# An xLSTM layer with a two-of-eight expert network: more and earlier lists of expert tiles, weights split two a step, constants waited for one by one

### What is the reference?

```python
def _parallel_stabilized(qh, kh, vh, ig, fg):
    log_fg = jax.nn.log_sigmoid(fg)
    cs = jnp.cumsum(log_fg, axis=2)
    ltr = jnp.tril(jnp.ones((qh.shape[2], qh.shape[2]), dtype=bool))
    log_fg_mat = jnp.where(ltr, cs - jnp.swapaxes(cs, 2, 3), -jnp.inf)
    log_D = log_fg_mat + jnp.swapaxes(ig, 2, 3)
    max_log_D = jnp.max(log_D, axis=-1, keepdims=True)
    D = jnp.exp(log_D - max_log_D)
    qk = jnp.einsum('bhsd,bhtd->bhst', qh, kh) / jnp.sqrt(jnp.float32(DH))
    C = qk * D
    normalizer = jnp.maximum(jnp.abs(jnp.sum(C, axis=-1, keepdims=True)), jnp.exp(-max_log_D))
    return jnp.einsum('bhst,bhtd->bhsd', C / (normalizer + EPS), vh)
...
def _L0_ffn_ref(x, router_w, w1, w2):
    xf = x.reshape(-1, C)
    probs = jax.nn.softmax(jnp.einsum('nc,ec->ne', xf, router_w), axis=-1)
    top_w, top_i = jax.lax.top_k(probs, TOP_K)
    top_w = top_w / jnp.sum(top_w, axis=-1, keepdims=True)
    comb = jnp.einsum('nk,nke->ne', top_w, jax.nn.one_hot(top_i, E, dtype=xf.dtype))
    h = jax.nn.gelu(jnp.einsum('nc,ech->enh', xf, w1), approximate=False)
    y = jnp.einsum('enh,ehc->enc', h, w2)
    return jnp.einsum('ne,enc->nc', comb, y).reshape(B, T, C)
x = x + _L0_xattn_ref(_layernorm(x), ctx, ctx, igate, igate_bias, fgate, fgate_bias, outnorm_scale)
x = x + _L0_ffn_ref(_layernorm(x), router_w, w1, w2)
```

### What does the change do?

The first list comes after step 4, from the first three groups (17 tiles), with further lists after the steps 6, 8 and 9 (16, 16 and 22 tiles). Step 6 takes three tiles. The steps 1 and 3 split two experts each, so that all are split by step 3; the next expert's load is issued ahead of a store; VectorE does the low part of a step's first expert earlier in the step. ScalarE and TensorE no longer wait for all four constant loads at the start. Some operations of ScalarE, VectorE and TensorE change their place within a step.

```diff
-SPLIT = {-1: (0,), 0: (1, 2), 1: (3,), 2: (4,), 3: (5,), 4: (6,), 5: (7,)}
-BEATS = {7: 8, 8: 8, 9: 8}
-STAGES = {5: (0, 25), 9: (25, TILES)}
+SPLIT = {-1: (0,), 0: (1, 2), 1: (3, 4), 2: (5,), 3: (6, 7)}
+BEATS = {6: 3, 7: 8, 8: 8, 9: 8}
+STAGES = {4: (0, 17), 6: (17, 33), 8: (33, 49), 9: (49, TILES)}
...
-            sp.dma_start(gate_b[:, :, :], gate_b_in).then_inc(s_cst, 16)
+            sp.dma_start(gate_b[:, :, :], gate_b_in).then_inc(s_sml, 16)
             load_x(1)
             sp.dma_start(cbf[:, :], cb.bitcast(BF16)).then_inc(s_cbf, 16)
...
+            sp.dma_start(gam[:, :], gamma.rearrange("(o d) -> o d", o=1).to_broadcast([P, D])).then_inc(s_sml, 16)
+            sp.dma_start(rwT[:, :, :], rw_t).then_inc(s_sml, 16)
...
                 for e in SPLIT.get(T - 1, ()):
-                    store_w(e)
                     if e + 2 < NE:
                         load_w(e + 2)
+                    store_w(e)
...
-            pe.wait_ge(s_cst, N_CST)
+            pe.wait_ge(s_cst, 16)
...
             def logits(g):
+                if g == 0:
+                    pe.wait_ge(s_sml, N_SML)
...
+                if T == min(BEATS):
+                    tile_turn(0, 0, 0)
                 if t is not None:
                     scores(t, 0)
...
-                if T == min(BEATS):
-                    tile_turn(0, 0, 0)
+                if n is not None and T in BEATS:
+                    centre(n)
                 quarters(T, part, 0, 1)
...
             act.preload_act_table_set("natural_log_exp_and_others")
-            act.wait_ge(s_cst, N_CST)
...
             def rows_left(g):
+                if g == 0:
+                    act.wait_ge(s_cst, 16)
...
+                if l is not None and T not in BEATS:
+                    router_exp(l)
                 if T in BEATS:
                     act.preload_act_table_set("gelu_and_others")
+                if n is not None and T in BEATS:
+                    centred(n, 0)
+                    centred(n, 1)
...
                 if m is not None:
-                    x1_norm(m)
+                    x1_norm(m, 0)
...
+                if m is not None:
+                    x1_norm(m, 1)
+                if m is not None and T not in BEATS:
+                    router_turned(m, 0)
                 if k is not None:
                     x_norm(k)
+                if m is not None and T not in BEATS:
+                    router_turned(m, 1)
...
-            dve.wait_ge(s_cst, N_CST)
+            dve.wait_ge(s_cst, 16)
+            dve.wait_ge(s_sml, N_SML)
...
+                if T == min(BEATS):
+                    copies(0, 0, 0)
                 if_l(router, 5)
...
                 quarters(T, part, 16, 18)
+                low_now = SPLIT.get(T, ())[:1] if T >= 0 else ()
+                for e in low_now:
+                    weights_low(e, 0)
                 if_t(head_var, 0)
...
                 for j in range(2, 6):
                     if_t(head_var, j)
+                for e in low_now:
+                    weights_low(e, 1)
                 quarters(T, part, 20, 32)
-                for e in SPLIT.get(T, ()):
-                    weights_low(e)
+                for e in SPLIT.get(T, ())[len(low_now):]:
+                    weights_low(e, 0)
+                    weights_low(e, 1)
```

More of the change, by code:

```diff
@@ L253, in build @@
         s_cst = sem("constants_loaded")
+        s_sml = sem("small_weights_loaded")
         s_cbf = sem("half_constants_loaded")
@@ L350, in build @@
         s_apart = {n: sem(f"waits_apart_{n}") for n in ("sp", "pe", "dve", "pool")}
-        N_CST = 16 * 4
+        N_SML = 16 * 3
         NR = 10
@@ L422, in _ @@
             load_k(0)
-            sp.dma_start(gate_b[:, :, :], gate_b_in).then_inc(s_cst, 16)
+            sp.dma_start(gate_b[:, :, :], gate_b_in).then_inc(s_sml, 16)
             load_x(1)
             sp.dma_start(cbf[:, :], cb.bitcast(BF16)).then_inc(s_cbf, 16)
-            sp.dma_start(gam[:, :], gamma.rearrange("(o d) -> o d", o=1).to_broadcast([P, D])).then_inc(s_cst, 16)
-            sp.dma_start(rwT[:, :, :], rw_t).then_inc(s_cst, 16)
+            sp.dma_start(gam[:, :], gamma.rearrange("(o d) -> o d", o=1).to_broadcast([P, D])).then_inc(s_sml, 16)
+            sp.dma_start(rwT[:, :, :], rw_t).then_inc(s_sml, 16)
             load_k(1)
@@ L754, in step @@
                 quarters(T, part, 1, 3)
+                if n is not None and T not in BEATS:
+                    centre(n)
                 if n is not None:
-                    centre(n)
                     cumsum(n)
@@ L803, in x_norm, with x1_norm @@
                 ins.then_inc(s_xn, 1)
[L805 to L808, removed]
+            def x1_norm(g, h):
+                if h == 0:
+                    act.wait_ge(s_nm2, g + 1)
+                    act.wait_ge(s_sc[g % 2], 16 * (2 * G * (g // 2) + 1))
+                for b in (2 * h, 2 * h + 1):
                     ins = act.activation(rowb[g % 2][:, b, 0:D], xa[:, G * g + b, :], ACT.Identity,
                                          bias=nm2[:, b:b + 1], scale=rs2[:, b:b + 1])
-                    if b % 2 == 1:
-                        ins.then_inc(s_xn2, 1)
+                ins.then_inc(s_xn2, 1)
             def turned(g, h):
@@ L956, in step @@
                     values(t, 0)
-                if n is not None:
+                if n is not None and T not in BEATS:
                     centred(n, 0)
@@ L962, in step @@
                     values(t, 1)
-                if l is not None and T not in BEATS:
-                    router_exp(l)
                 quarters(T, part, 6, 8)
                 if m is not None:
-                    x1_norm(m)
+                    x1_norm(m, 0)
                 if n is not None:
@@ L983, in step @@
                     quarters(T, part, 16, 20)
-                    if m is not None:
+                    if m is not None and T in BEATS:
                         router_turned(m, 0)
                     quarters(T, part, 20, 24)
-                    if m is not None:
+                    if m is not None and T in BEATS:
                         router_turned(m, 1)
@@ L1058, in scores, with weights_low @@
                                          ALU.mult, ALU.mult).then_inc(s_ct, 1)
-            def weights_low(e):
+            def weights_low(e, half):
                 p = e % 2
+                if half == 1:
+                    return weights_low_2(e, p)
                 dve.wait_ge(s_wh1, e + 1)
@@ L1064, in weights_low, with weights_low_2 @@
                                          ALU.mult, ALU.subtract).then_inc(s_wl1, 1)
+            def weights_low_2(e, p):
                 dve.wait_ge(s_wh2, e + 1)
@@ L1396, in step @@
                 if_t(scores, 1, 1)
-                if T == min(BEATS):
-                    copies(0, 0, 0)
                 quarters(T, part, 0, 2)
```

### What does the profiler show before the change?

One profiled execution on the slowest core, in us unless ns is written; L12 is line 12 of the kernel. 1 busy time (PEld: TensorE's weight loads), 2 busy tenths in 40 slices (PEclk: granted clock), 3 DMA queues, 4 the chain that ended last, 5 costly groups with the idle time before them and its releaser, 6 DMA issues.

```text
span 659.3 us, 18266 instructions
## 1 busy us (share of the span) xinstructions
PE 574.7 (87%) x6000; PEld 463.9 (70%) x6008; DVE 381.4 (58%) x1122; ACT 326.3 (49%) x633; POOL 241.7 (37%) x186
## 2 busy tenths in 40 slices
PE   1898598798886499979999879999999999999992
PEld 1676576586764487767878658888888887788881
DVE  1369498678887355745558535555555555555540
ACT  2583857657724255354544424444444444444440
POOL 1013137567486127146226322222322322222221
PEclk9797799789988599979999989999999999999997
DMA  8687876785349454725838393333653238633321
GB/s 284 243 315 261 333 274 230 281 313 204 125 177 338 174 159 106 196 48 143 281 57 246 79 301 61 50 49 48 186 159 55 42 54 265 205 51 48 49 26 21
DMA packets 52653, 107.77 MB, mean 163 GB/s; under 512 B 5681, under 2 KB 37553, under 8 KB 51569
## 3 DMA queue, kind: packets, MB, share of 16 engines
q1 hardware_dynamic: 35792, 85.26, 37.5%
q0 software_dynamic: 13392, 18.10, 16.0%
q10 hardware_dynamic: 3408, 3.69, 1.7%
HBM read 184.34 MB, written 40.13 MB: 340 GB/s over the span
## 4 chain that ended last, share of the span: by engine, by line
PE 62%; DMA 9%; issue 9%; POOL 7%; DVE 6%; ACT 4%; SPq 2%; ACTq 0%; DVEq 0%; POOLq 0%
PE bank L711 17%; PE bank L691 9%; PE bank L692 9%; PE bank L693 9%; PE bank L713 9%; POOL hrs L1471 4%; PE bank L614 2%; PE bank L672 2%; DMA wring<-wsplit 2%; DMA rows<-rowb,slot 2%; POOL rows L1479 2%; DMA xrow<-rows 2%; DMA wring<-in_w 2%; PE bank L541 1%; ACT rowb L809 1%
## 5 line engine op out<-in xcount | busy, mean ns | idle before, releaser
L1508 POOL DMA_INDIRECT out<-yo,dst x71 | 113.0, 1591 | 277.2 <-DVE yo L1316 141.6
L691 PE MATMUL bank<-wcv,wring 128*128 128x128 f16 x1136 | 200.0, 220 | 10.0 <-DVE wcv L1294 4.8
L1310 DVE TENSOR_TENSOR wcv<-wcv 128x512 f16<-128x512 f32 x142 | 98.3, 692 | 176.9 <-ACT wcv L910 110.1
L692 PE MATMUL bank<-wcv,wring 128*128 128x128 f16 x1136 | 200.1, 221 | 0.0
L693 PE MATMUL bank<-wcv,wring 128*128 128x128 f16 x1136 | 200.1, 220 | 0.0
L711 PE MATMUL bank<-wring,wcv 128*128 128x512 f16 x568 | 194.4, 382 | 0.1
L908 ACT ACTIVATE wcv<-bank 128x512 f32<-128x512 f32 x142 | 84.8, 597 | 201.8 <-PE bank L693 201.0
L713 PE MATMUL bank<-wring,wcv 128*128 128x256 f16 x568 | 155.9, 274 | 0.0
L691 PEld LDWEIGHTS bank<-wcv,wring 128*128 128x128 f16 x1136 | 112.1, 99 | 28.0 <-issue 13.7
L692 PEld LDWEIGHTS bank<-wcv,wring 128*128 128x128 f16 x1136 | 112.0, 99 | 1.5
L693 PEld LDWEIGHTS bank<-wcv,wring 128*128 128x128 f16 x1136 | 112.1, 99 | 0.0
(11 more groups left out here) (151 smaller groups left out, 743.8 us busy)
## 6 DMA issues: line engine op xcount, KB each, us to landing
wring<-wsplit SPq DMA_DIRECT2D x284, 512.0 KB
wring<-in_w SPq DMA_DIRECT2D x16, 1024.0 KB, 12.6
xrow<-rows SPq DMA_DIRECT2D x71, 130.0 KB, 2.1
wsplit<-wring SPq DMA_DIRECT2D x4, 2048.0 KB, 7.5
wsplit<-wcv SPq DMA_DIRECT2D x4, 2048.0 KB, 8.0
xa<-in_x SPq DMA_DIRECT2D x8, 512.0 KB, 9.6
kT<-in_ctx_t SPq DMA_DIRECT2D x7, 512.0 KB, 10.2
out<-xa SPq DMA_DIRECT2D x4, 512.0 KB, 13.7
```

The lines of the kernel that those rows point to most:

```text
L691: pe.matmul(o, hi, xT[k][:, c, :], start=(c == 0), stop=False)
L692: pe.matmul(o, hi, xT[k][:, CK + c, :], start=False, stop=False)
L1310: dve.tensor_tensor(gl[o % 2][a][:, :, :], gf[a].rearrange("p (m n) -> p m n", m=4), gh[o % 2][a][:, :, :], ALU.subtract).then_inc(s_glo, 1)
L1508: pool.indirect_dma_start(out=out[:, :], out_offset=bass.IndirectOffsetOnAxis(ap=dst[o][:, 0:1], axis=0), in_=yo[o], in_offset=None, compu ...
```

### How long did it take before?

| | before |
|---|---|
| median of 3 runs | 659.9 us (659.73 to 660.05) |
| the profiled execution | 661.25 us, span 659.3 us |
| TensorE matmuls busy | 574.7 us, 87% of the span |
| VectorE, ScalarE, GpSimd busy | 381.4, 326.3, 241.7 us |
| DMA packets' bytes | 107.77 MB, mean 163 GB/s |
| TensorE's granted clock, mean | 0.947 |

### What was expected?

TensorE was taken as the limit from step 9 on, with chains over all engines before; 26 us removed less 7 us added gave 19 us, plus 2 us for the clock: 639 us, 8 in 10 between 624 and 652 us.

### What happened to the run time?

The edit cost 5.2% of the run time.

The changed kernel takes 695.87 us (median of 10 runs), the kernel before 660.72 us in the same comparison. Nine of the ten lie between 692.96 and 699.18 us; the tenth, 704.96 us, was a slow run, and the ratio leaves it out. The ratio is 1.0517, with a 95% interval of 1.0481 to 1.0553: 5% slower, where 639 us had been forecast.

What follows compares the result with a forecast made beforehand.

Steps and rivals of the forecast that it cites:

- the waits for ring weights may double, 3 us: TensorE's 3.0 us of waits for ring weights may double, as four lists walk the experts twice as often: 3 us added.
- The forecast's way to the slower side, 667 us: Reloads of 2 MB crowd the queue; a 2.1 us wait at some 15 expert changes, 31.5 us instead of 3: 667 us.
- Step 6's three tiles are taken from the end, and 3 us fall into holes: 16.5 us of work taken from the end; most lengthens step 6, an estimated 3 us falls into TensorE's holes there.
- The 11.5 us ahead of step 7 go with the list and the weights a step earlier: At step 7 TensorE's waits for scores (4.2 us) and first tile's rows (7.3 us) go, their transfers running beside step 5.
- 3 us at the start and 4 us at the gates: TensorE's 14.1 us start wait for normalised rows loses 3 us; its 6.1 us gates wait in step 1 loses 4 us.
- The second wait for rows, 4.5 us, goes: At the border to the last list, TensorE's 4.5 us wait goes, as that list is ready long before its tile.
- A further step with tiles costs 4 us at its border: One more step with tiles repeats the 4.8 us wait at its border, estimated as 4 us added.
- 2 us more if the clock no longer dips: A further 2 us saved, an estimate, if the clock no longer dips after TensorE's long hole.
- the gains forecast as 26 us: Sum removed: 11.5 ahead of step 7, 3 step 6 holes, 4.5 second rows wait, 3 start, 4 gates.

### Why was the prediction wrong?

**The main cause.** The four lists load a ring slot 30 times with expert weights where the two lists did so 15 times. While such a load of 2.1 MB is under way, the add of a tile's rows into the output lands in 4 to 9 us, with a median of 7.6, instead of 3.8. These adds go strictly one after the other, and had little to spare: 4.6 us from start to start when undisturbed, against 5.5 us of TensorE for a tile. With twice the reloads they become the slowest chain and set the end. Three runs show it. With half of the reloads of the changed kernel left out it takes 666.0 us instead of 695.9. With all reloads, but two adds under way at a time, it takes 667.5 us. And 15 useless reloads put into the kernel before take it from 661.0 to 692.6 us (a single run).

The measured 695.9 us lie 57 us above the forecast of 639 us. Leaving out half of the reloads takes back 30 of them (3 had been allowed for), and leaving out the three tiles beside step 6 as well takes back 7 more, down to 658.6 us. The 20 us that are left are gains that were forecast and did not come; below they are explained only in part.

The Trainium skill (DMA: Bandwidth & Descriptors, "Queues, rings and completion order") says that each DMA engine takes turns between the queues that have work for it. The trace fits this: GpSimd's adds and SyncE's weight loads go through different queues, and an add beside a load of 7.2 us was followed by the next only after 8.6 us, not 4.6. Which DMA engine served which packet is not shown here.

**The step that failed most: "the waits for ring weights may double, 3 us".** The doubling of the reloads was right, but they were priced by TensorE's own wait for the weights alone. That wait did grow, from 3.0 to 9.2 us. The price that mattered was paid by the adds, which the forecast did not mention: 28 us came back with two adds under way and all reloads kept. Between the tiles 27 and 70 a tile took 6.05 us instead of 5.53, 22 us in all, and the adds that lagged behind the last tile took another 12 us. The forecast's way to the slower side, 667 us, put 31.5 us on the same reloads. That is near the 30 us measured, but by luck: it too had TensorE waiting for weights, which came to 9.2 us in all. Its time was too low because it kept the gains that did not come.

**"Step 6's three tiles are taken from the end, and 3 us fall into holes".** The sign was wrong. With half of the reloads left out, the kernel takes 666.0 us with the three tiles beside step 6 and 658.6 us without them: they cost some 7 us. In the changed kernel the time from one group's head normalisation to the next is 50.3 us over step 6, where it was 22.5 us without tiles before (181.35 to 203.81 us). The 27.8 us more are spent on about 2.7 tiles, which are 15 us in the later stretch. TensorE is busy for 38.6 of these 50.3 us, with a granted clock of 0.84 (its last columns are the clock, the DMA share and GB/s):

```profile
182.60:232.90 50.30, 38.62 (x317) 31.11 (x316) 24.72 (x94) 20.13 (x44) 19.89 (x17) 0.84 0.20 62
```

In that stretch step 6 also prepares the last group; the tiles' transposes share a bank with the group's, and in the changed kernel TensorE waited 5.0 us for VectorE to empty it. Putting these transposes back behind the scores removed that wait, but other waits came in its place, and tile 27 started only 1.7 us earlier; so the bank is not the whole of it, and whether it is any part the times do not settle. How much of the rest is the lower clock and how much the waits was not separated.

**"The 11.5 us ahead of step 7 go with the list and the weights a step earlier".** These were 4.2 us of waiting for the scores and 7.3 us for the first tile's rows. Both waits left that place, but the 7.3 us needed no earlier list. With the two lists and tile steps of before, and only the earlier splitting, loads and places, the kernel takes 656.3 us against 661.0, and its first three ring loads are asked for 12.3 us earlier. Before the change the last expert's store was issued only at 185.76 us, and the loads, which wait for it, at 196.87 us.

Nor did the earlier lists bring much by tile 27: without tiles beside step 6, it starts at 388.51 us with four lists and at 389.61 us with two (396.24 us before; one profiled run of each). TensorE's waits for the scores did not shrink in all: 6.1 us before, 6.5 us after, in other steps.

**"3 us at the start and 4 us at the gates".** The first came: TensorE's wait for the first normalised rows fell from 14.1 to 10.8 us. The second did not. TensorE's 6.1 us wait for the gates became two, 3.6 us in step 1 and 4.0 us in step 2. Before, ScalarE had waited in step 1 for the load of an expert's weights, with the gates' work queued behind. The changed kernel issues the load ahead of the store of the split weights. ScalarE must wait for that store before it overwrites them, and now does so in two steps (before, then after):

```profile
ACT wcv L870 <- DMA wring<-in_w: 9.5, 1, 9.5
```

```profile
ACT wcv L877 <- DMA wsplit<-wcv: 14.9, 2, 7.8
```

The stores of split weights landed in 7.8 us before and in 13.4 us after (medians); in the changed kernel six of the eight were issued right behind a load. What was gained was soon given back. The head normalisation of group 1 on GpSimd starts 4.5 us earlier than before (76.2 us for 80.7), that of group 2 then 3.3 us later (107.0 for 103.7). Between the two lies the second of ScalarE's waits, 7.1 us, beside the loads and stores that follow the two splits of step 1, with the DMA engines full (the column before the last, 1.00; before the change 0.72 in the same 20 us):

```profile
80.00:100.00 20.00, 13.45 (x111) 11.31 (x108) 15.14 (x46) 10.29 (x19) 3.07 (x5) 0.91 1.00 376
```

That the store's place behind the load costs this time was not tried by itself. By group 5 the changed kernel stands at 182.6 us, before it stood at 181.3.

**"The second wait for rows, 4.5 us, goes".** It went, and this did take the changed lists: in the changed kernel TensorE no longer waits for a tile's rows at all, while with the two lists of before and the rest of the change it still waits 4.6 us.

**"A further step with tiles costs 4 us at its border".** TensorE's waits for the copies of VectorE behind a transpose show two long ones, 5.0 us in step 6 and 4.8 us in a later step, where before there was one of 4.8. That is right in size, though the one in step 6 stands at the group's own transposes and not at a tile.

**"2 us more if the clock no longer dips".** Between 200 and 300 us the mean granted clock did rise, from 0.88 to 0.96, but between 100 and 200 us it fell from 0.93 to 0.88, and over the whole span from 0.947 to 0.934. What the clock is worth was not separated.

In sum, of the gains forecast as 26 us those at the waits for rows and for the first normalised rows were real, and most of them were lost again elsewhere; the early tiles cost instead of gaining, and the reloads cost ten times their forecast.

### What carries over to other kernels?

Before adding transfers that "only" use spare bandwidth, look for a chain of transfers that wait for one another, and for its margin. Here each add had 4.6 us of a tile's 5.5, and a second load every few tiles was enough to make it the limit; its lag shows only where the buffers run out, as a wait of an engine that had never waited for it. A list made in more pieces is not free either: each piece goes through all experts again, so count the reloads from the data before choosing how many pieces to make.

### What was not expected of the hardware?

A scattered add of 128 rows of 1 KB landed in 3.7 to 4.3 us alone, and in up to 9.0 us beside loads of 2.1 MB (up to 9.3 us in the kernel before). TensorE itself was hardly touched by the same traffic: with 217 GB/s moved, and two adds under way, it did 1187 products in 100 us, against 1202 with 92 GB/s before the change.
